# Five mixing parts, a filter split by output columns, and reordered engine programs between two expert layers

## The edit

The mixing parts become 2, 2, 4, 4 and 4 tiles (`MIXED`). The filter's pieces are now 512 columns of one tile: the 48 that units 0 to 2 need come first, ten of them squared ahead of the first slot loop and put through Tanh after it, 38 inside it; the last quarter (16 pieces, units 3 and 4) is filtered during the second graph layer, and units 3 and 4 wait for it piece by piece. The products of units 0 and 1 (and 2 for the first two parts) come first. For units 0 and 1 GpSimd computes the layer scales instead of VectorE. GpSimd's additions of beta come after the returns, and the read of the flag on SyncE after the slots. The exact path for rows of over 350 entries, which is not taken here, is adapted.

```diff
+    MIXED = [(0, 2), (2, 2), (4, 4), (8, 4), (12, 4)]
+    NM = len(MIXED)
-    FILTER_FROM, FILTER_TO = DOWN, MAIN - 1
-    PIECES = FILTER_TO - FILTER_FROM
-    PIECE = 3 * NT * N // (4 * PIECES) // 32 * 32
-    LATE_PIECES = 8
-    LATE_PIECE = (NT * N - PIECES * PIECE) // LATE_PIECES
+    FILTER_FROM, FILTER_TO = DOWN, MAIN
+    WIDE_UNITS, CHUNKS = 3, 3 * NT
+    EARLY = CHUNKS - (FILTER_TO - FILTER_FROM)
...
         def piece(k):
-            return adj_flat[:, bass.ds(k * PIECE, PIECE)]
+            j, c = divmod(k, WIDE_UNITS)
+            return adjT[:, j, c * GW:(c + 1) * GW]
+        def late_piece(j):
+            return adjT[:, j, WIDE_UNITS * GW:N]
...
# SyncE: loads of the mixed rows
+                for g, (t0, n) in enumerate(MIXED if l == 0 else [(g * GT, GT) for g in range(NG)]):
+                    sp.dma_start(tok[l][:, t0:t0 + n, :, :].rearrange("p t k d -> p t (k d)"),
...
# GpSimd
+            def unit_scales(l):
+                for u in (0, 1):
+                    pool.wait_ge(unit_stats, 2 * l + u + 1)
+                    scale_and_shift(UNITS[u][0], UNITS[u][1], stats_ready[l])
+            unit_scales(0)
             send_tokens(0)
+            return_rows(0)
             pool.wait_ge(xn_ready[0], 3)
             pool.wait_ge(xn_small, 2)
+            for t0, n in MIXED:
+                xg = xres[:, t0:t0 + n, :]
+                steps.inc(G.tensor_tensor(xg, xg, beta[:, :].unsqueeze(1).to_broadcast([P, n, D]), ALU.add))
...
+            unit_scales(1)
             send_tokens(1)
             return_rows(1)
...
# ScalarE, after the first slot loop
-            for k in range(LATE_PIECES):
-                if k % 2 == 0:
-                    gatesT_out(k // 2)
-                filter_piece(PIECES + k, late_piece(k))
+            for k in range(EARLY):
+                if k < NG:
+                    gatesT_out(k)
+                filter_piece(k, piece(k))
...
+            def late_filter(first, end):
+                for j in range(first, end):
+                    filter_piece(CHUNKS + j, late_piece(j))
+            for m in range(3):
+                next_tokens(m)
+                next_turned(m)
+                next_hidden(m)
+                next_features(m)
+            next_tokens(3)
+            next_turned(3)
+            next_hidden(3)
+            next_tokens(4)
+            late_filter(0, 2)
+            next_features(3)
+            next_turned(4)
+            next_hidden(4)
+            late_filter(2, 3)
+            next_features(4)
+            late_filter(3, 5)
             aggregated_out(1, 0)
+            late_filter(5, 12)
+            tokens_out(1, 0)
             aggregated_out(1, 1)
-            tokens_out(1, 0)
             xnT_out(1, 0)
             tokens_out(1, 1)
+            late_filter(12, 13)
             xnT_out(1, 1)
+            late_filter(13, 15)
             aggregated_out(1, 2)
+            late_filter(15, 16)
             aggregated_out(1, 3)
...
# VectorE
             def statistics(l, u):
                 t0, n = UNITS[u]
+                if u < 2:
+                    layer_stats(xres, t0, unit_stats, n)
+                    return
...
             dve.wait_ge(gates_ready, 1)
+            for k in range(EARLY):
+                square_piece(piece(k))
...
-            for k in range(LATE_PIECES):
-                square_piece(late_piece(k))
-                if k in (4, 6):
-                    bias_in(k // 2 - 2)
-            bias_in(2)
-            bias_in(3)
-            steps.wait()
...
-            for g in range(NG):
-                combine(0, g, xagg)
+            for g in range(NG - 1):
+                bias_in(g)
+            steps.wait()
+            for m, (t0, n) in enumerate(MIXED):
+                if m == 1:
+                    bias_in(NG - 1)
+                combine(0, m, t0, n, xagg)
...
+            dve.wait_ge(xn1_scale, NM)
+            for j in range(12):
+                square_piece(late_piece(j))
             run(V.tensor_copy(base[:], base0[:]))
             residual(1, 0)
             statistics(1, 0)
+            for j in range(12, NT):
+                square_piece(late_piece(j))
+            gate_unit(1, 0)
             residual(1, 1)
             statistics(1, 1)
-            gate_unit(1, 0)
             rank_unit(1, 0)
             gate_unit(1, 1)
             residual(1, 2)
+            rank_unit(1, 1)
             statistics(1, 2)
-            rank_unit(1, 1)
...
# TensorE
-            todo = [(u, j) for j4 in (0, GT) for u in (0, 1) for j in range(j4, j4 + GT)]
-            todo += [(0, j) for j in range(2 * GT, 3 * GT)] + [(1, j) for j in range(2 * GT, 3 * GT)]
-            todo += [(u, j) for u in (0, 1) for j in range(3 * GT, NT)]
-            todo += [(u, j) for u in range(2, NU) for j in range(NT)]
+            parts = [range(t0, t0 + n) for t0, n in MIXED]
+            todo = [(u, j) for p in (0, 1) for u in (0, 1, 2) for j in parts[p]]
+            todo += [(u, j) for u in (0, 1) for j in parts[2]]
+            todo += [(u, j) for u in (0, 1) for p in (3, 4) for j in parts[p]]
+            todo += [(2, j) for p in (2, 3, 4) for j in parts[p]]
+            todo += [(u, j) for u in range(3, NU) for j in range(NT)]
...
+                    if u == WIDE_UNITS:
+                        pe.wait_ge(filtered, CHUNKS + j + 1)
```

More of the change, by code:

```diff
@@ L246, in gnn_moe_gnn_moe_kernel @@
         stats_ready = pair("stats_ready")
-        rstd_ready = sem("rstd_ready")
+        unit_stats = sem("unit_stats")
         xs_scale = sem("xs_scale")
@@ L280, in gnn_moe_gnn_moe_kernel @@
         row_out = [[sem(f"row_out{l}_{n}") for n in range(RING)] for l in range(2)]
-        tok_in = [[sem(f"tok_in{l}_{g}") for g in range(NG)] for l in range(2)]
+        tok_in = [[sem(f"tok_in{l}_{g}") for g in range((NM, NG)[l])] for l in range(2)]
         combined = pair("combined")
@@ L385, in _ @@
         def _(sp):
-            more = []
+            more, exceeded = [], []
             for r in range(RING):
@@ L429, in slots @@
                 sp.wait_ge(slots_known[l], 1)
-                fl = sp.value_load(flag[0:1, 0:1], min_val=0, max_val=N) if l == 0 else None
+                run_slots(step, 0, all_slots(slot_row, ENG.SP, E * RUN - P))
                 more.append(is_beyond(sp))
-                run_slots(step, 0, all_slots(slot_row, ENG.SP, E * RUN - P))
+                if l == 0:
+                    exceeded.append(sp.value_load(flag[0:1, 0:1], min_val=0, max_val=N))
                 for h in range(RING):
@@ L449, in slots @@
                 if l == 0:
-                    with sp.If(fl > 0):
+                    with sp.If(exceeded[0] > 0):
                         with sp.Fori(0, NT) as r:
@@ L571, in return_rows, with scale_and_shift @@
                     carry(0, x_finished[l])
-            def scale_and_shift(t0, signal):
-                r, v = rstd[:, t0:t0 + GT], shift[:, t0:t0 + GT]
-                steps.inc(G.tensor_scalar(v, mv[:, t0:t0 + GT, 1], EPS, None, ALU.add))
+            def scale_and_shift(t0, n, signal):
+                r, v = rstd[:, t0:t0 + n], shift[:, t0:t0 + n]
+                steps.inc(G.tensor_scalar(v, mv[:, t0:t0 + n, 1], EPS, None, ALU.add))
                 steps.wait()
-                steps.inc(G.tensor_tensor(r, v, neg_half[:], ALU.pow))
+                steps.inc(G.tensor_tensor(r, v, neg_half[:, 0:n], ALU.pow))
                 steps.wait()
-                steps.inc(G.tensor_tensor(v, mv[:, t0:t0 + GT, 0], r, ALU.mult))
+                steps.inc(G.tensor_tensor(v, mv[:, t0:t0 + n, 0], r, ALU.mult))
                 steps.wait()
@@ L605, in _ @@
                 last.then_inc(xs_ready, 1)
+            def unit_scales(l):
[3 more added lines that the diff above has]
+            unit_scales(0)
             send_tokens(0)
+            return_rows(0)
             pool.wait_ge(xn_ready[0], 3)
             pool.wait_ge(xn_small, 2)
-            for g in range(NG):
-                xg = xres[:, g * GT:(g + 1) * GT, :]
-                steps.inc(G.tensor_tensor(xg, xg, beta[:, :].unsqueeze(1).to_broadcast([P, GT, D]), ALU.add))
+            for t0, n in MIXED:
+                xg = xres[:, t0:t0 + n, :]
+                steps.inc(G.tensor_tensor(xg, xg, beta[:, :].unsqueeze(1).to_broadcast([P, n, D]), ALU.add))
             steps.wait()
[L614 to L619, removed]
-                steps.wait()
[L621 to L624, removed]
+            for m, (t0, n) in enumerate(MIXED):
+                pool.wait_ge(mix_stats, m + 1)
+                r, v = rstd[:, t0:t0 + n], shift[:, t0:t0 + n]
+                steps.inc(G.tensor_scalar(v, mv[:, t0:t0 + n, 1], EPS, None, ALU.add))
+                steps.wait()
+                G.tensor_tensor(r, v, neg_half[:, 0:n], ALU.pow).then_inc(mix_scale, 1)
+                pool.wait_ge(mix_scale, m + 1)
+                pool.wait_ge(xn1_stats, m + 1)
+                scale_and_shift(t0, n, xn1_scale)
+            unit_scales(1)
             send_tokens(1)
```

(160 more changed lines are left out.)

23 lines of the change are left out of this document (10 added, 13 removed).

## What the kernel has to compute

```python
x = x + elu((A_hat @ layernorm(x)) @ w)              # A_hat: adj + I, normalized by degree
n = layernorm(x)[None]
x = x + (layernorm_gamma_beta(n + top2_moe(n)))[0]   # relu experts, 128 -> 256 -> 128
n = layernorm(x)
filt = tanh(adj * adj) * (adj > 0)                   # then the 350 largest of each row
x = x + relu(filt_top350 @ (tanh(n @ W_proj + b_proj) @ W_gcn) + b_gcn)
x = x + top2_moe(layernorm(x)[None])[0]              # silu(h1) * h2 experts
```

## Baseline

| | |
|---|---|
| median of 3 runs | 508.67 us (505.9 to 509.25) |
| profiled execution, its own time | 507.16 us |
| its span in the profile | 505.3 us |
| mean granted TensorE clock | 0.83 |
| PE busy | 326.7 us (65%) |
| VectorE busy | 280.7 us (56%) |
| ScalarE busy | 184.6 us (37%) |
| GpSimd busy | 188.2 us (37%) |

### Profiler output for the unedited kernel

The page is one execution under the profiler, slowest core; times in us unless marked ns, Lnnn a source line. Parts: engine busy times, 40 slices in busy tenths (PEclk is TensorE's granted clock), DMA queues, the critical chain, the costliest instruction groups (busy, mean ns, idle before and its releaser), DMA issues. The chain is left out here.

```text
span 505.3 us, 7112 instructions
## 1 busy us (share of the span) xinstructions
PE 326.7 (65%) x1821; PEld 246.2 (49%) x1822; DVE 280.7 (56%) x1051; ACT 184.6 (37%) x398; POOL 188.2 (37%) x249
## 2 busy tenths in 40 slices
PE   2587999996310187777823999995520188777720
PEld 2575654685210176666621544574410188776720
DVE  3888760487383477888779910674183234333417
ACT  3786753452100067787732241311000133232310
POOL 3213302017378055666504310037165035554430
PEclk9888999998655588999955699998555599999975
DMA  8796612301014254554140280001073456655526
GB/s 302 271 379 243 202 49 69 99 2 52 32 48 116 75 142 147 154 168 135 28 161 1 62 270 1 1 17 53 16 205 103 131 186 217 198 190 185 176 70 194
DMA packets 50602, 65.04 MB, mean 129 GB/s; under 512 B 7332, under 2 KB 38481, under 8 KB 48512
## 3 DMA queue, kind: packets, MB, share of 16 engines
q1 hardware_dynamic: 31424, 38.51, 23.7%
q10 hardware_dynamic: 14400, 17.59, 10.8%
q0 software_dynamic: 4736, 8.47, 5.1%
HBM read 41.89 MB, written 12.94 MB: 109 GB/s over the span
## 5 line engine op out<-in xcount | busy, mean ns | idle before, releaser
L534 POOL DMA_INDIRECT expert_out<-slot_out,early x84 | 85.8, 1021 | 97.3 <-DVE early L1114 54.9
L520 POOL DMA_INDIRECT dispatched<-xmoe,pos x64 | 62.1, 971 | 109.1 <-DVE pos L988 90.8
L1369 PE MATMUL bank<-adjT,xagg 128*128 128x256 f32 (+1 forms) x248 | 92.3, 515 | 1.4 <-ACT xagg L793 0.8
L1369 PEld LDWEIGHTS bank<-adjT,xagg 128*128 128x128 f32 x248 | 47.7, 204 | 26.7 <-issue 22.2
L1284 PEld LDWEIGHTS bank<-ident,region 128*128 128x128 f32 x256 | 34.9, 160 | 34.6 <-issue 24.0
L1284 PE MATMUL bank<-ident,region 128*128 128x128 f32 x256 | 39.5, 305 | 18.5 <-DMA region<-in_adj_dram 14.8
L1398 PE MATMUL bank<-slotT,adjT 128*128 128x128 f32 x336 | 45.7, 280 | 0.1
L1239 DVE TENSOR_TENSOR hbuf<-adjT,bank 128x256 f32<-128x256 f32 x42 | 17.7, 421 | 48.3 <-ACT adjT L819 35.8
L884 DVE TENSOR_SCALAR_CACHE_REDUCE hbuf<-region 128x2048 bf16<-128x2048 f32 x16 | 36.5, 2279 | 11.3 <-DMA region<-in_adj_dram 10.7
L1398 PEld LDWEIGHTS bank<-slotT,adjT 128*128 128x128 f32 x336 | 42.0, 196 | 0.3 <-DVE slotT L1112 0.2
L1406 PE MATMUL bank<-ident,slot_in 128*128 128x128 f32 x84 | 24.4, 291 | 25.9 <-DMA slot_in<-dispatched 25.9
(11 more groups left out here) (174 smaller groups left out, 500.9 us busy)
## 6 DMA issues: line engine op xcount, KB each, us to landing
region<-in_adj_dram SPq DMA_DIRECT2D x16, 1024.0 KB, 7.5
adjT<-region ACTq DMA_DIRECT2D x42, 256.0 KB
slot_in<-dispatched SPq DMA_DIRECT2D x84, 65.0 KB
region<-in_L_ffn_w_dram ACTq DMA_DIRECT2D x42, 128.0 KB
region<-in_L_ffn_w_dram SPq DMA_DIRECT2D x2, 2048.0 KB, 11.3
region<-expert_out SPq DMA_DIRECT2D x4, 512.0 KB, 5.6
adjT<-expert_out SPq DMA_DIRECT2D x4, 512.0 KB, 5.7
expert_out<-slot_out,early POOLq DMA_INDIRECT x84
```

Of the source, the lines that this page charges most:

```text
L520: G.indirect_dma_start(out=dispatched, out_offset=bass.IndirectOffsetOnAxis(ap=pos[:, k, t:t + 1], axis=0), in_=xmoe[:, t, :], in_offset=N ...
L534: G.indirect_dma_start(out=expert_out, out_offset=bass.IndirectOffsetOnAxis(ap=early[:, s:s + 1], axis=0), in_=slot_out[:, h, :], in_offse ...
L1369: product = T.matmul(sum_bank(u), xagg[:, j, :], adjT[:, j, t0 * P:(t0 + n) * P], start=(j == 0), stop=last)
```

## Forecast, written ahead of the run

Between the slot loops VectorE's mixing, then TensorE's products, then GpSimd's scatters of the second routing bound the kernel. 22 us from the scatters and 1 from the first slot loop: 508.7 - 23 = 486 us, range 474.0 to 498.0.

## On the chip

Run time went down by 4.9%.

The changed kernel takes 482.85 us (median of 10 executions), the kernel before 507.79 us in the same session. The ratio is 0.9508, 95% interval 0.947 to 0.9547: 4.9% faster. The profiled execution took 485.27 us, with a span of 483.5 us.

What follows compares the result with a forecast made beforehand.

Steps and rivals of the forecast that it cites:

- The start of the mix: VectorE's first mix after the first slot loop: begins near 254 instead of 260.83 us, some 6.5 us earlier.
- The stretch: Mixing and TensorE's products: a part of two takes about 5 us, products begin near 268, last features near 297 instead of 307.
- Unit 0's residual: Behind TensorE's products: near 301 instead of 316.76 us, 15 us earlier, half from the earlier start, half from products already done.
- From residual to first scatter: Routing of unit 0 ahead of GpSimd's scatters: 19 us after its residual before, 17 in the sum for the scatters' end.
- The scatters: GpSimd's 32 scatters of the second routing, 40.4 us: without a stall they end at 358 instead of 388.5; 22 us taken.
- The first slot loop: Filter pieces of 512 instead of 640 columns in the first slot loop: a gain of 1 us or little more.
- the middle of the two cases: Scatters' end: 30 us earlier without a stall, 15 us with one as long as before; the middle, 22 us, was taken.

## Afterwards

### Why the prediction was right in its sum and wrong in its last step

The forecast was 486 us, from 474 to 498; measured are 482.85 us. The main cause of the gain is that unit 0 of the second routing is ready for GpSimd's scatters 20.0 us earlier, at 315.63 instead of 335.64 us, because VectorE was cleared ahead of the mix, TensorE had less left to do after the last features, and unit 0's routing was shortened. 4.3 us of the 20.0 are no gain of the change, since the untouched first stage of this execution was that much shorter; in another kernel with the same code up to this scatter, the one in which GpSimd pauses later, the gain counted from the end of that stage is 20.0 us instead of 15.7. The shift is not lost behind it.

**The start of the mix (forecast: 6.5 us earlier, near 254).** The mechanism was right. Counted from the last row that the first slot loop returns, the first mix comes after 6.13 us instead of 13.16: 7.0 us. The profile's 249.68 us is earlier than 254 since this execution's untouched first stage was 4.3 us shorter. With the filter's last quarter put back ahead of the mix alone, the kernel took 1.9% more, 9.8 us. That is more than the change saved there by this count, and in this variant one square of VectorE took 5.98 us instead of 0.68 while GpSimd added beta for 5.08 us. In the kernel before these additions stood ahead of the first slot loop; the change moved them behind it, and the late squares had to leave that place for this to be free.

**The stretch (forecast: a part of two tiles takes about 5 us, products from 268, last features near 297).** The first two parts took 6.07 and 4.84 us, products began at 262.51, and the last features were copied by 294.9 (266.8 and 299.2 without the shorter first stage). From the first mix to the last features it was 44.7 us with five parts and 45.3 us with four, so the small parts bring the features hardly earlier. They make TensorE start sooner on work that would stand behind the last features.

**Unit 0's residual (forecast: 301, so 15 us earlier, half by the earlier start, half by TensorE's products).** It came at 300.21, and this hit is in part luck: without the shorter first stage it would be near 304.5, 12.3 us earlier and not 15. The halves were nearly right: 7.0 us are the stretch from the last returned row to the first mix, 5.4 us the one from there to the residual (50.53 us instead of 55.93). Between the last step of the features and unit 0's turn TensorE had 12 matmuls in 5.40 us to do, where it had 22 in 9.61 us before. With four parts and the products in the old order, the kernel took 1.0% more, 5.1 us; first mix to residual was 54.5 us instead of 50.5. Filter and parts undone together cost 3.2%, 16.4 us, near the sum of 9.8 and 5.1: the two gains lie on one chain.

**From residual to first scatter (the text had 19 us, the sum took 17).** It was 18.88 us before and 15.42 after. The text of the forecast did not say what shortened it, and it was mis-sized by 1.6 us. With the layer scales of units 0 and 1 back on VectorE it took 17.30 us, with unit 0 gated later again 17.15: two small edits of the change, of about 1.8 us each in one trace each.

**The scatters (forecast: they end 30 us earlier without a stall of ScalarE, 15 with one as long as before, and the second slot loop starts earlier by as much, so 22).** This step failed. The stall was there and longer than before, 16.46 us against 13.67 of ScalarE and 13.78 against 12.84 of GpSimd, and the last scatter ended 16.7 us earlier, at 371.74 instead of 388.48, much as the forecast has it for this case. But the second slot loop's first returned row came 22.2 us earlier, so the end of the scatters did not set its start. What the forecast left out is the slot plan, which TensorE spreads to all partitions when the last unit is routed: it came at 389.61 before, 1.1 us after the last scatter had ended, and at 368.96 in the changed kernel, 2.8 us ahead of that end, 20.7 us earlier. The plan hangs on ScalarE, and the stall is no fixed loss for it. The stall ends 22.7 us after the first scatter in every kernel in which the 16 scatters of units 0 and 1 follow each other without a gap (22.82 us before, 22.70 after, 22.67 to 22.73 in four variants), 2.6 to 2.7 us after the 16th scatter. So it moves with the first scatter, and what follows it takes as long as before: from ScalarE's release to the plan 31.2 us before and 30.6 after. The sum came out right because the middle of the two cases happened to be near the shift of the first scatter; this was luck.

A variant in which GpSimd paused after unit 0's eight scatters freed ScalarE 12.7 us after the first scatter instead of 22.7, which shows that the stall depends on the scatters. The plan came 44.7 us after the first scatter instead of 53.3, but the first load of slot rows 57.9 us instead of 61.6, and the time shows no gain (ratio 0.9532 against 0.9508). So a shorter stall brings the plan forward, and then something behind the plan, the filling of the runs or the last scatters, holds the loop.

**The first slot loop (forecast: 1 us or little more).** From first to last returned row it took 68.1 us before and 69.1 after, but 64.2 to 66.9 in six variants with the same loop, so this execution of the changed kernel had the longest of seven. Where the loop is short the mix tends to follow later, so the two are better taken together: from the first returned row to the first mix 81.3 us before, 75.2 after, 70.5 to 74.0 in four variants with the filter as the change has it, and 79.7 and 81.6 with its last quarter back ahead of the mix. Up to the mix the change thus gains 6 to 11 us, and all of it or nearly all goes with the place of that quarter.

**What the forecast put at nothing.** On SyncE the change moves two reads, of the flag and of whether there are more slots, behind the loads of the slot loop. From the row of slots that VectorE writes to the first returned row it took 17.28 us in the first routing before, and 15.88 us, within 0.01, in all seven kernels with this edit; in the second routing 17.04 us before and 16.09 after. This is some 2.4 us in all. No run undoes that edit alone, and in the first routing GpSimd's additions of beta have left this place as well, so the cause is not shown.

**What remains open.** With filter and parts both undone the kernel was still 1.7% (8.6 us) faster than before. 4.0 us of it are the routing of unit 0, 2.5 us the stretches from the row of slots to the first returned row in both routings (15.88 against 17.28, 15.90 against 17.04); the rest, some 2 us, is within what one trace each can't settle. Nor is it settled what ScalarE lacks in its stall, and what the first load of slot rows waits for when the plan is early.

### What to carry to other kernels

Work that nothing needs yet should leave the stretch that every later stage waits for and go where that engine's row in the timeline shows a long wait (here 24.48 us of VectorE ahead of the residual). Cut the first pieces of a serial stage small, and order the work behind it by what is needed first, not to finish the stage sooner, but to let the next engine work off what would otherwise stand behind the last piece. Before a stall is counted as lost, ask what ends it: one that ends a fixed time after another event moves with that event. And before the end of a long row of operations is taken for the start of the next stage, look for what else that stage waits for, here a plan that came 1.1 us after the last scatter.

### What the runs showed of the hardware

**ScalarE stands while scatters run on.** While GpSimd's scatters of 128 rows followed each other at 1.26 us, ScalarE stood at an operation whose inputs had long been there: in the changed kernel TensorE's products of that stretch had ended by 328.7 us and ScalarE took unit 3's sums out at 338.33. It does not stand from the first scatter on: these began at 315.63, and ScalarE worked until 321.87. With unit 0 gated later there was a gap of 2.94 us behind the eighth scatter, and ScalarE took the same sums out at 330.92, while unit 1's scatters ran. The release is marked "remote" in the changed kernel. The Trainium skill's page "Runtime: NRT & Kernel Launch", section "Instruction fetch mechanics", says that an engine's instructions are refilled in blocks of 16 KiB through a DMA queue of the engine's own. The page of the profile agrees on the size for queue q8 (16 packets, 0.26 MB), while the packets of q14 are half as large (26 packets, 0.21 MB). In the kernel before no packet of an instruction queue lies between 346 and 360 us, inside and at the end of the stall, and in the changed kernel the only one inside it lies near 332 us, 6 us before the release, so the trace does not show that a late block is what ScalarE waited for.

**Additions of GpSimd stop VectorE.** One square over two reads of on-chip memory took 5.98 us instead of 0.68, spanning 5.08 us of GpSimd's additions; with filter and parts both undone one took 5.84 us over 4.95 us of additions. The Trainium skill's page "SBUF — State Buffer", section "SBUF: two separate sides", says that VectorE and GpSimd share one pair of ports by an exclusive lock, which a VectorE operation with two inputs in that memory needs as well when the GpSimd operation reads that memory; whichever starts first has the pair for the whole instruction, and the other "fully blocks". The trace agrees on the blocking, and it shows more: VectorE was held not for one of GpSimd's instructions (0.75 to 1.28 us) but through all five, which came back to back, although by its record the square began at 241.0, 0.3 us ahead of the first addition.
